# Lag transforms taken on sums and differences of lags n and 256 - n

**Profile.** How to read it: one execution, slowest core, us unless ns; L and a number is a source line. 1 busy time by engine, 2 the same in 40 slices (tenths; PEclk the granted TensorE clock), 3 DMA queues, 4 the chain that set the end, 5 groups by cost and what they waited for, 6 DMA issues and landing times.

```text
span 2708.4 us, 38028 instructions
## 1 busy us (share of the span) xinstructions
PE 2599.7 (96%) x13312; PEld 1658.5 (61%) x13312; DVE 1820.4 (67%) x4710; ACT 1009.2 (37%) x1778; POOL 2156.1 (80%) x1558
## 2 busy tenths in 40 slices
PE   4999967899999999999999999999999999999999
PEld 3666655566666666666666666666666666654444
DVE  6888879667776677667776677667775677544100
ACT  4788746433344234433344234433332233201000
POOL 5799999788997899888997899878897899655222
PEclk8999988999999999999999999999999999999999
DMA  8399998956786687957796678956775587858953
GB/s 319 102 257 276 268 245 184 267 160 235 246 263 198 201 261 254 267 163 230 249 263 198 201 257 258 267 162 229 245 229 170 203 259 230 201 181 300 272 172 116
DMA packets 550031, 613.41 MB, mean 226 GB/s; under 512 B 322640, under 2 KB 448720, under 8 KB 532176
## 3 DMA queue, kind: packets, MB, share of 16 engines
q1 hardware_dynamic: 549840, 610.99, 75.0%
HBM read 383.35 MB, written 151.00 MB: 197 GB/s over the span
## 4 chain that ended last, share of the span: by engine, by line
PE 79%; POOL 10%; DMA 4%; DVE 3%; issue 2%; SPq 2%; ACT 0%; POOLq 0%; DVEq 0%; ACTq 0%
PE f_ps L814 15%; PE f_ps L816 15%; PE f_ps L818 15%; PE a_ps L740 10%; PE a_ps L698 10%; PE a_ps L779 6%; PE a_ps L794 3%; PE a_ps L795 3%; POOL p_lo L1174 2%; POOL a_zu L1081 1%; POOL a_zv L1081 1%; POOL f_x1p L1081 1%; DMA p_hi_t<-p_hi 1%; POOL a_rows L1081 1%; POOL a_zf L1081 1%
## 5 line engine op out<-in xcount | busy, mean ns | idle before, releaser
L814 PE MATMUL f_ps<-f_whi,f_hhi 128*128 128x512 f16 x2048 | 776.9, 379 | 6.6 <-issue 2.8
L816 PE MATMUL f_ps<-f_wlo,f_hhi 128*128 128x512 f16 x2048 | 776.9, 379 | 0.0
L818 PE MATMUL f_ps<-f_whi,f_hlo 128*128 128x512 f16 x2048 | 776.7, 379 | 0.0
L898 ACT ACTIVATE a_side<-a_ps 128x256 f32<-128x256 f32 (+1 forms) x192 | 87.0, 454 | 1043.2 <-PE a_ps L779 808.0
L740 PE MATMUL a_ps<-a_w_lag,lags 128*128 128x256 f16 x3072 | 356.8, 273 | 2.2 <-DMA a_w_lag<-a_w_row 1.3
L818 PEld LDWEIGHTS f_ps<-f_whi,f_hlo 128*128 128x128 f16 x2048 | 200.6, 98 | 242.0 <-issue 0.8
L816 PEld LDWEIGHTS f_ps<-f_wlo,f_hhi 128*128 128x128 f16 x2048 | 200.5, 98 | 230.5 <-issue 0.6
L740 PEld LDWEIGHTS a_ps<-a_w_lag,lags 128*128 128x128 f16 x3072 | 300.8, 98 | 62.0 <-issue 5.1
L814 PEld LDWEIGHTS f_ps<-f_whi,f_hhi 128*128 128x128 f16 x2048 | 200.5, 98 | 221.3 <-issue 7.2
L1081 POOL TENSOR_TENSOR a_prod<-a_prod,a_tf 128x512 f32<-128x512 f32 x128 | 160.4, 1276 | 166.1 <-DVE a_tf L1208 166.1
L1081 POOL TENSOR_TENSOR a_zv<-a_zv,a_tw 128x512 f32<-128x512 f32 x128 | 183.2, 1450 | 122.7 <-DVE a_tf L1208 122.6
(11 more groups left out here) (133 smaller groups left out, 4993.7 us busy)
## 6 DMA issues: line engine op xcount, KB each, us to landing
f_whi<-whi_scratch SPq DMA_DIRECT2D x128, 512.0 KB, 4.8
f_wlo<-wlo_scratch SPq DMA_DIRECT2D x128, 512.0 KB, 5.6
a_rows<-in_x_dram SPq DMA_DIRECT2D x62, 1024.0 KB, 8.5
vs<-in_ctx_dram SPq DMA_DIRECT2D x64, 512.0 KB, 6.3
xs<-in_x_dram SPq DMA_DIRECT2D x64, 512.0 KB, 6.9
parts_scratch<-a_so SPq DMA_DIRECT2D x64, 512.0 KB, 6.9
x_scratch<-a_rows SPq DMA_DIRECT2D x32, 1024.0 KB, 5.1
f_x1p<-x_scratch SPq DMA_DIRECT2D x32, 1024.0 KB, 6.8
```

The source lines that it names most:

```text
L814: nc.tensor.matmul(f_ps[:, t, :], h_hi[q][:, kq, rows_t], w_hi[u % WR][:, :, kq, :], start=(k == 0), stop=False)
L816: nc.tensor.matmul(f_ps[:, t, :], h_hi[q][:, kq, rows_t], w_lo[u % WR][:, :, kq, :], start=False, stop=False)
L818: mm = nc.tensor.matmul(f_ps[:, t, :], h_lo[q][:, kq, rows_t], w_hi[u % WR][:, :, kq, :], start=False, stop=(k == DB - 1))
L898: return nc.scalar.activation(out, source, ACT.Copy, **how)
```

**Old kernel.**

- time, median of 3 executions: 2713.62 us (2708.38 to 2715.58)
- profiled execution, its own time: 2710.2 us
- profiled execution, span: 2708.4 us
- TensorE matmul busy: 2599.7 us, 96% of the span
- TensorE weight load busy: 1658.5 us, 61%
- VectorE busy: 1820.4 us, 67%
- ScalarE busy: 1009.2 us, 37%
- GpSimd busy: 2156.1 us, 80%
- line 740, matmuls of the lag transforms: 3072 matmuls
- mean granted TensorE clock: 0.988

**Reference program.**

```python
x = x + autocorrelation(layernorm(x), ctx, ctx)      # 8 x 512 x 2048, 8 heads
x = x + ffn(layernorm(x))                            # W 2048 x 2048 plus 16 rank-16 updates

def autocorrelation(Q, K, V):                        # along the 512 positions, per column
    corr = ifft(fft(q) * conj(fft(k))).real
    w, idx = top_k(corr, 12)
    w = softmax(w)
    out = sum over i of w[i] * v[min(idx[i] + pos, 511)]
```

**Patch.** The constant matrices of the lag transforms are laid out for the lags in two halves of 128, [256, 1, ..., 127] and [0, 255, ..., 129] (twice for the 512 lags, as the two halves h of a row). The columns of the inverse transform follow that order, so that the lags n and 256 - n stand at the same place of the two halves. ScalarE copies the second half of each row of kept weights from PSUM to SBUF (copy_far), and VectorE writes the differences over the second half and the sums over the first, for all places but the first (lags 256 and 0). Each of the four lag matrices is then applied to the sums alone or to the differences alone, in three float16 matmuls instead of six; two matmuls more for each of the two matrices of class 0 bring in lag 0 and the Nyquist sum. The scaled copy, the low half and the output's copy wait for the fold.

```diff
--- before.py
+++ after.py
@@ -69,10 +69,16 @@
     return np.concatenate([p, 2 * T - 1 - p, 2 * T + p, L - 1 - p])
 
 
+def lag_order():
+
+    n = np.arange(1, T)
+    return np.concatenate([[T], n, [0], 2 * T - n])
+
+
 def transform_matrices():
 
     half = 2 * T
-    at, lag = np.arange(T) + 0.5, np.arange(half)
+    at, lag = np.arange(T) + 0.5, lag_order()
     even, odd = np.arange(0, T, 2), np.arange(1, T, 2)
     cyc = 2 * np.pi * np.concatenate([even, odd]) / half
     neg = 2 * np.pi * (np.arange(T) + 0.5) / half
@@ -82,10 +88,17 @@
                      np.cos(np.outer(at, neg)), np.sin(np.outer(at, neg))])
     fold[1][:, 0] = nyquist
 
-    lags = np.stack([np.cos(np.outer(lag, cyc)), np.sin(np.outer(lag, cyc)),
-                     np.cos(np.outer(lag, neg)), np.sin(np.outer(lag, neg))])
-    lags[1][:, 0] = -np.cos(np.pi * lag)
-    lags = lags.reshape(4, 2, T, T).transpose(2, 1, 0, 3)
+    near = lag[T:].copy()
+    near[1:] = lag[1:T]
+    sums_at, parts_at = lag[:T], near
+    lags = np.stack([np.cos(np.outer(sums_at, cyc)), np.sin(np.outer(parts_at, cyc)),
+                     np.cos(np.outer(parts_at, neg)), np.sin(np.outer(sums_at, neg)),
+                     np.zeros((T, T)), np.zeros((T, T))])
+    lags[1][:, 0] = 0
+    lags[1][0, 0] = -1
+    lags[4][0, :] = 1
+    lags[5][:, 0] = -np.cos(np.pi * sums_at)
+    lags = lags.transpose(1, 0, 2)
     high = lags.astype(np.float16)
     low = (lags - high).astype(np.float16)
 
@@ -98,6 +111,11 @@
     out[1][0] /= 2
     return {"fold": fold.transpose(1, 0, 2), "lags": np.stack([high, low], axis=1), "inv": inv.transpose(2, 0, 1, 3),
             "out": out.transpose(1, 0, 2), "ident": np.eye(T), "ident16": np.eye(T).astype(np.float16)}
+
+
+def lags_of(weights):
+
+    return weights.rearrange("p (h a l) -> p h a l", h=2, a=2)
 
 
 def at_least(engine, sem, value):
@@ -162,7 +180,7 @@
         self.x, self.values, self.consts = x, values, consts
         self.stat = sb("stat", [T, 2, 2, TB])
         self.fold = sb("fold", [T, 4, T])
-        self.lags = sb("lags", [T, 2, 2, 4, T], F16)
+        self.lags = sb("lags", [T, 2, 6, T], F16)
         self.inv = sb("inv", [T, 2, 2, 2 * T])
         self.outm = sb("outm", [T, 4, T])
         self.ident16 = sb("ident16", [T, T], F16)
@@ -328,6 +346,8 @@
         top_b_cut = sem("a_top_b_cut")
         all_marked = sem("a_all_marked")
         kept = sem("a_kept")
+        far_copied = sem("a_far_copied")
+        lags_folded = sem("a_lags_folded")
         share_known = sem("a_share_known")
         scaled = sem("a_scaled")
         total_scaled = sem("a_total_scaled")
@@ -733,14 +753,20 @@
 
             def lags(pair, h, mm_done):
 
+                sums, differences = 2 * h, 2 * h + 1
                 for k in range(2):
                     for cls in range(2):
-                        for j in range(2):
-                            for constant, part in ((0, 0), (0, 1), (1, 0)):
-                                mm = nc.tensor.matmul(ps[:, pair + k, cls, :], lag_mat[:, constant, j, 2 * cls + k, :],
-                                                      w_lag[:, part, 2 * h + j::TB, :],
-                                                      start=(j == 0 and constant + part == 0),
-                                                      stop=(j == 1 and constant == 1))
+                        main = sums if cls == k else differences
+                        out = ps[:, pair + k, cls, :]
+                        extra = cls == 0
+                        for constant, part in ((0, 0), (0, 1), (1, 0)):
+                            mm = nc.tensor.matmul(out, lag_mat[:, constant, 2 * cls + k, :], w_lag[:, part, main::TB, :],
+                                                  start=(constant + part == 0), stop=(constant == 1 and not extra))
+                        if extra:
+                            other = differences if k == 0 else sums
+                            for part in range(2):
+                                mm = nc.tensor.matmul(out, lag_mat[:, 0, 4 + k, :], w_lag[:, part, other::TB, :],
+                                                      start=False, stop=(part == 1))
                     mm.then_inc(mm_done, 1)
 
             def turn_weights(n):
@@ -973,17 +999,24 @@
                     nc.scalar.activation(wts[:, g, :], corr[:, g, :], ACT.Exp, bias=minus_max[:, g:g + 1]
                                          ).then_inc(exp_done, 1)
 
+            def copy_far(n):
+                for g in range(SUB):
+                    act.wait_ge(kept, SUB * n + g + 1)
+                    copy(side[:, g, :].rearrange("p (h l) -> p h l", h=2), lags_of(corr[:, g, :])[:, :, 1, :]
+                         ).then_inc(far_copied, 1)
+
             def scale(n):
                 at_least(act, w_turned, 2 * (n - dma_turns(n)))
                 at_least(act, w_dma, 32 * dma_turns(n))
                 for g in range(SUB):
                     act.wait_ge(share_known, SUB * n + g + 1)
+                    act.wait_ge(lags_folded, SUB * n + g + 1)
                     copy(w_row[:, 0, g, :], corr[:, g, :], scale=share[:, g:g + 1]).then_inc(scaled, 1)
 
             def copy_output(n):
                 act.wait_ge(out_mm, 2 * (n + 1))
                 at_least(act, out_moved, n)
-                act.wait_ge(corr_folded, SUB * min(n + 2, N))
+                act.wait_ge(lags_folded, SUB * min(n + 2, N))
                 copy(skew[:, :, :], ps[:, 2:4, 1, :]).then_inc(out_copied, 1)
 
             def row_normalise(w, r):
@@ -1058,6 +1091,7 @@
                 if w + 1 < N:
                     move_upper(w + 1)
                 if w < N:
+                    copy_far(w)
                     scale(w)
                 if 0 < w <= PREPARED:
                     tile_scaled(2 * w - 2)
@@ -1289,11 +1323,18 @@
                 for g in range(SUB):
                     dve.wait_ge(total_scaled, SUB * n + g + 1)
                     nc.vector.reciprocal(share[:, g:g + 1], total[:, g:g + 1]).then_inc(share_known, 1)
+                for g in range(SUB):
+                    dve.wait_ge(far_copied, SUB * n + g + 1)
+                    by_lag, copied = lags_of(corr[:, g, :]), side[:, g, :].rearrange("p (h l) -> p h l", h=2)
+                    near, far = by_lag[:, :, 0, 1:T], by_lag[:, :, 1, 1:T]
+                    nc.vector.tensor_tensor(far, near, copied[:, :, 1:T], ALU.subtract)
+                    nc.vector.tensor_tensor(near, near, copied[:, :, 1:T], ALU.add).then_inc(lags_folded, 1)
 
             def weights_low(n):
 
                 for g in range(SUB):
                     dve.wait_ge(scaled, SUB * n + g + 1)
+                    dve.wait_ge(lags_folded, SUB * n + g + 1)
                     nc.vector.scalar_tensor_tensor(out=w_row[:, 1, g, :], in0=corr[:, g, :], scalar=share[:, g:g + 1],
                                                    in1=w_row[:, 0, g, :], op0=ALU.mult, op1=ALU.subtract
                                                    ).then_inc(w_low, 1)
```

**Predicted.** TensorE's own work was taken to set the time in 50 of 64 windows: 2713.6 us, less 87 for fewer matmuls, plus 10 for late transposes or GpSimd, plus 14 for the first windows, gave 2651 us, range 2622 to 2690.

**Outcome.** Run time went down by 2.3%.

| | before | after |
|---|---|---|
| time, median | 2712.13 us (4 executions) | 2651.29 us (2646.52 to 2654.33, 4 executions) |
| profiled execution, own time | 2710.2 us | 2646.52 us |
| profiled execution, span | 2708.4 us | 2644.7 us |
| TensorE matmul busy | 2599.7 us | 2502.4 us |
| VectorE busy | 1820.4 us | 1900.1 us |

The ratio of the times is 0.9774, with a 95% interval of 0.9754 to 0.9795: 2.3% faster.

What follows compares the result with a forecast made beforehand.

Steps and rivals of the forecast that it cites:

- the sum: Whole kernel: 2713.6 - 87 + 10 + 14 = 2651 us.
- 10 us in all: Windows limited by TensorE: 0.2 us a window allowed for transposes landing late or for GpSimd, 10 us added.
- The term of 14 us for the start: First 14 windows, where TensorE is not the limit: 1 us lost per window, 14 us added.
- mostly exposed: First 14 windows: the weights' dependent loop mostly shows the added 1.7 us, against 1.75 us less TensorE that partly counts.
- The delay of the weights: Between top-k and scaled copy: added ScalarE copies, VectorE operations and hand-overs make weights ready some 1.7 us later.
- The strongest way to the other side: Late weights cost 2.5 us in each of 50 windows, 1 us in first ones; about 2766 us; slower: chance 0.06.

Runs made afterwards that it cites:

- The fold alone: Changed kernel with copies and fold kept but 24 matmuls a call again: 2714.69 us, ratio 1.0011 to the kernel before.
- the cut alone: Changed kernel without ScalarE's far-half copy and VectorE's fold, 16 matmuls a call on unfolded weights: 2643.07 us, ratio 0.9745 to the kernel before.

**Why the prediction was right, and which of its terms were wrong.**

The main cause is as forecast: matmuls taken from an engine that had no gap. The program has three stretches: a start up to the first matmul of the feed-forward product, a middle from there to the last matmul of the lag transforms, and an end. In the middle TensorE was busy 1902.4 of 1903.7 us at a granted clock of 1.00, and each of the 50 windows there lost 16 of its matmuls. The prediction put this at 0.87 us for each of the two calls of the lag transforms in a window and 1.75 us a window. The trace shows 1.75 us for the 16 matmuls of a call instead of 2.62 us for 24, and an undisturbed window of 36.30 us instead of 38.05: 87.5 us over 50 windows. With the 16 matmuls a call but the fold left out the kernel took 2643.07 us, with the fold and all 24 matmuls a call 2714.69 us, where the kernel before took 2711.23 us beside them. The cut makes the gain, and the fold costs little: 3.5 us beside 24 matmuls, 8.2 us beside 16.

That the predicted 2651 us met the measured 2651.29 us so closely is luck. Against the sum, the middle lost 16 us more than was allowed, the start 11.5 us less, and the end, which was not in the sum, gave 4.6 us. These nearly cancel. (The three are sizes of the profiled executions, which lie 63.7 us apart; the medians lie 60.8 us apart, and the sum started from 2713.6 us where the median before is now 2712.13.)

The term "10 us in all", for transposes of the weights that land late or for GpSimd, was too small. The middle got 61.6 us shorter, not 87.5 us: it gave back 26 us. About 18 us of it are TensorE's idle time in front of the lags (19.5 us in 10 waits, against 1.3 us in one before). Of the other 8 us some 6 us fit TensorE's half clock behind three of these waits (1.4 to 1.7 us each) and at the middle's start (1.5 us), and 1.6 us is what ten waits cost beyond the idle time that the profile counts. The cause was only named in half. The prediction read the room in one window, where the transposes were issued at 1210.0 us and wanted at 1220.55 us. But the room differs from window to window. GpSimd adds the attention's output to the input in four tiles of 128 rows a batch, one a window. In these windows the transposes stand in the DMA queue behind the store of the added rows, and in the first three of them also behind a load of 1 MB. Of these three the second, one window in eight, is the tightest: in one batch of the kernel before, the addition ended 13.6, 10.3 and 11.8 us ahead of TensorE's turn for the transposed weights, and in the second the transposes landed just in time (9.4 us from issue to TensorE's turn). In the fourth, without the load, 8.7 us were enough before and 6.9 us after. GpSimd's work does not shrink with the window (1613.8 us in the middle before, 1613.4 us after; in that window 36.29 of 36.45 us busy), so that its row addition ended 7.1 us ahead of TensorE's turn instead of 10.3 us, and the shorter window was paid back at this place. The fold's delay is not the main cause: without the fold the middle still took 1839.8 us instead of 1842.1, with 16.5 us of these waits. With the transposes issued ahead of the 1 MB load, still behind the row addition, the kernel took 2629.04 us and the waits were 3.1 us; on the kernel before, the same order gave 2710.50 us against 2713.45 us. With three quarters of GpSimd's bias additions left out the changed kernel took 2636.93 us and the waits were 11.1 us. So the 1 MB load ahead of the transposes and the full GpSimd both have a part.

The term of 14 us for the start was too large. That stretch grew by 2.5 us, from 500.3 to 502.8 us. The fold alone lengthened it by 4.0 us, the cut alone shortened it by 0.7 us; these are single executions, and with other edits of the changed kernel, which leave the work of the start as it is, it took 501.8 to 504.6 us. What failed is the step that the added delay of a chunk is "mostly exposed" there: 14 chunks with about 1.3 us each would make 18 us. What hides the rest was not tried by a run. GpSimd is busy 446 of some 500 us there before and after, and TensorE's waits for GpSimd's products, 22.9 us before and 28.2 us after, are among its longest.

The delay of the weights was put at 1.7 us. From VectorE's first operation on a chunk's correlations to the end of the low half it took 12.89 us before (1197.91 to 1210.80) and 14.18 us after (1180.62 to 1194.80): 1.3 us.

The end, of which the prediction said nothing, took 299.8 us instead of 304.4. In it TensorE waited 1.7 us instead of 4.1 us, and its matmuls were busy 291.5 us instead of 293.5, at a mean granted clock of 1.00 instead of 0.99. That the change causes this is not shown: with the cut alone the end took 299.0 us and with the fold alone 304.0 us, but with the cut, the fold and a quarter of the bias additions 303.0 us.

The strongest way to the other side was that the transposes, held up behind other transfers, miss TensorE's turn in every window. The mechanism was the right one, but it struck in one window in eight, and in four others by at most 0.5 us: 40 of the 50 windows had no such wait at all, where 50 of 2.5 us would have cost 125 us.

**What to carry to other kernels.**

Where an engine has no gap, work taken from it is worth its start-to-start time, and it can be summed over the windows from one timeline. But the room of every other chain has to be read in the window where it is smallest, not in a typical one: a shorter period takes the same amount from each, and an engine with a fixed load of nearly a period turns into the next limit. After such a change look again at the order in a shared DMA queue: issuing a small transfer that TensorE waits for ahead of a large one that nobody needs soon gave 22 us here, and only about 3 us before the change.

**What the runs showed of the hardware.**

In the kernel after, transposing DMAs issued right behind a 1 MB load landed up to 9.4 us later. With the load moved behind them the longest landing was 6.0 us, and the median 3.3 us instead of 4.2 us.

TensorE's granted clock fell from 2.4 to 1.2 GHz after idle times of 4.12, 3.08 and 2.95 us and stayed full after others of 3.27 and 2.92 us, so that the length of the wait alone did not decide it. After the wait of 2.95 us the first matmuls still ran at full clock, and the clock fell about 1 us later. With the matmuls cut and the fold left out it fell after a wait of only 2.71 us.

VectorE's subtraction of 2048 columns with both inputs in SBUF, 2.28 us at its shortest, took up to 13.02 us while GpSimd's additions followed one another without a pause.
